# One core, the selective-scan stage of a six-stage model: states laid out tile by tile in half of the rounds, and rows of B and C brought by broadcast transfers

## What was changed

In the odd rounds (those whose driving term TensorE makes) the two states of a round are laid out tile by tile, (tile of 128 tokens, state, token) instead of (state, token): one product with 256 columns takes the place of two with 128, and the decays, the rows of C and the reading of the states in `y_sums` follow that order. The 24 products that spread the rows of B and C, and their 24 copies by ScalarE, are left out; `e_ssm` rows are written to a DRAM buffer instead and 16 broadcast transfers bring them to all partitions. ScalarE and VectorE take the channel tiles through the softplus in two halves, each with its logarithms before the next half's exponentials.

```diff
@@ -338,7 +338,7 @@
         e_wdt = ar.take(DI)
         e_ssm = ar.take(N)
         e_B = wbuf[:, 1, 0:8 * N]
-        e_diag = wbuf[:, 1, 8 * N:16 * N].rearrange("p (n i t) -> p n i t", n=8, i=NT)
+        e_diag = wbuf[:, 1, 8 * N:16 * N].rearrange("p (k i n t) -> p k i n t", k=4, i=NT, n=2)
         e_BT = ar.take(NT * NS, NT)
         e_dxT = ar.take(2 * N, 2)
         e_C = [hn[:, 0:8 * N], wbuf[:, 0, 0:8 * N]]
@@ -370,11 +370,13 @@
             by_pool = sum(i % STEPS in POOL_WEIGHS for i in range(j + 1))
             return by_pool, j + 1 - by_pool
 
-        e_row_at = {}
-
-        def e_rows_in(which, j):
-
-            return e_row_at[which, 2 * (j % STEPS) + 1]
+        ssm_rows = nc.dram_tensor("ssm_rows", (2 * NS, N), F32, kind="Internal").ap()
+
+        def by_tiles(v, n):
+            return v.rearrange("p (i n t) -> p i n t", i=NT, n=2)[:, :, n, :]
+
+        def in_tiles(v):
+            return v.rearrange("p (i t) -> p i t", i=NT)
 
         def e_by_pe(j):
             return j % 2 == 1
@@ -448,6 +450,7 @@
             eng.sem_inc(waits_passed, 1)
 
         rows_summed = sem("rows_summed")
+        ssm_out, scan_rows_in = sem("ssm_out"), [sem("scan_rows%d_in" % g) for g in range(4)]
         pe_inputs, diag_made, dx_turned, dxT_made = sem("pe_inputs"), sem("diag_made"), sem("dx_turned"), sem("dxT_made")
         y_taken, picked, inputs_made = sem("y_taken"), sem("picked"), sem("inputs_made")
 
@@ -1010,16 +1013,8 @@
                         mm = nc.tensor.transpose(ps[:, bank, P * i:P * (i + 1)], e_dx[:, c, P * i:P * (i + 1)], ident)
                     return mm
 
-                for g in range(NS // G):
-                    for which, first, n_rows in (("B", 0, 2), ("C", NS, 4)):
-                        for n in range(G * g, G * g + n_rows):
-                            group(ringS, lambda k: ps[:, k, :],
-                                  [(ident[0:S, RANK + first + n:RANK + first + n + 1].broadcast_to([S, P]), e_ssm[0:S, :])])
-                            e_row_at[which, n] = fillsS.n
-                    if g == 2:
-                        pe.wait_ge(delta_made, 1)
-                        ringS.fill(turned_inputs(0, ringS.claim(pe)))
-
+                pe.wait_ge(delta_made, 1)
+                ringS.fill(turned_inputs(0, ringS.claim(pe)))
                 all_emptied(ringS, ringV)
 
                 def project(c, tiles_of):
@@ -1039,9 +1034,9 @@
                     if j >= 3:
                         pe.wait_ge(h_made, j - 1)
                     for i in range(NT):
-                        for n in range(2):
-                            mm = nc.tensor.matmul(ps[:, 2 + n, P * i:P * (i + 1)], e_dxT[:, c % 2, P * i:P * (i + 1)],
-                                                  e_diag[:, m - 1 + n, i, :], start=True, stop=True)
+                        mm = nc.tensor.matmul(ps[:, 2 + i // 2, 2 * P * (i % 2):2 * P * (i % 2 + 1)],
+                                              e_dxT[:, c % 2, P * i:P * (i + 1)], flat(e_diag[:, m // 2, i, :, :]),
+                                              start=True, stop=True)
                     mm.then_inc(pe_inputs, 1)
 
                 def y_sums(j):
@@ -1062,8 +1057,12 @@
                     else:
                         pe.wait_ge(hc_dve, by_dve)
                     for n in range(2):
-                        mm = nc.tensor.matmul(ps[:, Y_BANK, :], ident, e_hC[:, 2 * (j % 4) + n, :],
-                                              start=(m == 0 and n == 0), stop=(m == STEPS - 1 and n == 1))
+                        if e_by_pe(j):
+                            out, state = in_tiles(ps[:, Y_BANK, :]), by_tiles(e_states(e_hC, j), n)
+                        else:
+                            out, state = ps[:, Y_BANK, :], e_hC[:, 2 * (j % 4) + n, :]
+                        mm = nc.tensor.matmul(out, ident, state, start=(m == 0 and n == 0),
+                                              stop=(m == STEPS - 1 and n == 1))
                     mm.then_inc(y_made, 1)
                     if m in (1, 2) and c:
                         project(c - 1, (m,))
@@ -1484,28 +1483,22 @@
                     act.wait_ge(dt_arg, p + 1)
                     nc.scalar.activation(e_pair(e_dx, p), e_pair(e_dA, p), ACT.Exp, scale=-1.0).then_inc(dt_exp, 1)
 
-                for p in range(4):
+                def arguments(p):
+
                     for c in (2 * p, 2 * p + 1):
                         from_bank(e_de[:, c, :], whole, ACT.Identity, bias=col("b_dt")[:, c:c + 1])
-                    if p:
+                    if p % 2:
                         small_exp(p - 1)
                     act.wait_ge(ringS.emptied, takes.n)
                     nc.scalar.activation(e_pair(e_dA, p), e_pair(e_de, p), ACT.Abs).then_inc(dt_arg, 1)
-                small_exp(3)
-                act.wait_ge(neg_a, 2)
-                nc.scalar.activation(e_ln_cut, e_cut, ACT.Ln, bias=1.0)
+                    if p % 2:
+                        small_exp(p)
+
                 def logs(p):
 
                     act.wait_ge(dt_cut, p + 1)
                     nc.scalar.activation(e_pair(e_hC, p), e_pair(e_dx, p), ACT.Square, scale=SQ_SCALE, bias=e_sq_bias)
                     nc.scalar.activation(e_pair(e_dA, p), e_pair(e_dA, p), ACT.Ln, bias=1.0).then_inc(dt_ln, 1)
-
-                def rows_of(g):
-
-                    for n in range(G * g, G * g + 2):
-                        from_bank(e_B[:, N * (n // 4 * 2 + n % 2):N * (n // 4 * 2 + n % 2 + 1)], whole, ACT.Copy)
-                    for n in range(G * g, G * (g + 1)):
-                        from_bank(e_C[n // 8][:, N * (n % 8):N * (n % 8 + 1)], whole, ACT.Copy)
 
                 def decays(j):
                     c, m = j // STEPS, j % STEPS
@@ -1521,20 +1514,25 @@
                             act.wait_ge(delta_made, c // 2 + 1)
                     for n in range(2):
                         a = NS * c + 2 * m + n
-                        out = e_kept_decay(j)[:, N * n:N * (n + 1)] if e_by_pe(j) else ps[:, n, :]
-                        ins = nc.scalar.activation(out, e_de[:, c, :], ACT.Exp, scale=e_negA[:, a:a + 1])
+                        if e_by_pe(j):
+                            out, delta = by_tiles(e_kept_decay(j), n), in_tiles(e_de[:, c, :])
+                        else:
+                            out, delta = ps[:, n, :], e_de[:, c, :]
+                        ins = nc.scalar.activation(out, delta, ACT.Exp, scale=e_negA[:, a:a + 1])
                     ins.then_inc(da_made, 1)
 
+                arguments(0)
+                arguments(1)
+                act.wait_ge(neg_a, 2)
+                nc.scalar.activation(e_ln_cut, e_cut, ACT.Ln, bias=1.0)
                 logs(0)
                 logs(1)
-                rows_of(0)
+                arguments(2)
+                arguments(3)
                 logs(2)
-                rows_of(1)
                 logs(3)
+                from_bank(e_dxT[:, 0, :], whole, ACT.Copy)
                 decays(0)
-                rows_of(2)
-                from_bank(e_dxT[:, 0, :], whole, ACT.Copy)
-                rows_of(3)
                 for j in range(1, 8 * STEPS):
                     decays(j)
                     c, m = j // STEPS, j % STEPS
@@ -1638,7 +1636,7 @@
                 pool.wait_ge(ringS.emptied, marks["BT"])
                 for m in range(1, STEPS, 2):
                     for n in (2 * m, 2 * m + 1):
-                        nc.gpsimd.tensor_tensor(e_diag[:, m - 1 + n % 2, :, :],
+                        nc.gpsimd.tensor_tensor(e_diag[:, m // 2, :, n % 2, :],
                                                 ident.rearrange("p (i t) -> p i t", i=1).broadcast_to([P, NT, P]),
                                                 e_BT[:, :, n:n + 1].broadcast_to([P, NT, P]), ALU.mult).then_inc(diag_made, 1)
 
@@ -1648,7 +1646,7 @@
                     if j < 4:
                         pool.wait_ge(delta_made, j + 1)
                     if j < STEPS:
-                        pool.wait_ge(ringS.emptied, e_rows_in("B", j))
+                        pool.wait_ge(scan_rows_in[j // 2], 64)
                     if j >= 4:
                         pool.wait_ge(h_made, j - 3)
                         pool.wait_ge(hc_pool, e_weighed(j - 4)[0])
@@ -1661,7 +1659,7 @@
 
                     pool.wait_ge(h_made, j + 1)
                     if j < STEPS:
-                        pool.wait_ge(ringS.emptied, e_rows_in("C", j))
+                        pool.wait_ge(scan_rows_in[j // 2], 64)
                     if j >= 4:
                         pool.wait_ge(y_made, j - 3)
                     nc.gpsimd.tensor_tensor(e_states(e_hC, j), e_states(e_h, j), e_rows_of("C", j),
@@ -2433,10 +2431,11 @@
                     link(V.tensor_tensor(u, z, e_pair(e_xv, p), ALU.mult))
                     V.memset(z.rearrange("p (b s) -> p b s", s=S)[:, :, 0:1], 1e28).then_inc(delta_made, 1)
 
-                for p in range(4):
-                    cut(p)
-                for p in range(4):
```

(19 more changed lines are left out.)

## The computation

```python
def _forward(x, W_in, conv_w, conv_b, W_x, W_dt, b_dt, A_log, D, W_out):
    xv = silu(causal_conv(x @ W_in) + conv_b)
    ssm = xv @ W_x
    dt_raw = ssm[..., :DT_RANK]                      # 32 columns
    Bp = ssm[..., DT_RANK:DT_RANK + D_STATE]         # 16 columns
    Cp = ssm[..., DT_RANK + D_STATE:]                # 16 columns
    delta = jax.nn.softplus(dt_raw @ W_dt + b_dt)
    A = -jnp.exp(A_log)
    dA = jnp.exp(delta[..., None] * A)
    dBx = delta[..., None] * Bp[:, :, None, :] * xv[..., None]
    _, h = jax.lax.associative_scan(comb, (dA, dBx), axis=1)   # h[t] = dA[t] h[t-1] + dBx[t]
    y = jnp.einsum('bldn,bln->bld', h, Cp)
    y = y + xv * D
    return y @ W_out
```

## The kernel as it stood

| what | before |
|---|---|
| time, median of 3 runs | 2333.87 us (2331.04 to 2336.32) |
| profiled execution: its own time | 2334.33 us |
| profiled execution: span | 2332.1 us |
| TensorE (PE) busy | 2045.5 us, 88% of the span |
| VectorE (DVE) busy | 1239.9 us, 53% |
| ScalarE (ACT) busy | 963.4 us, 41% |
| GpSimd (POOL) busy | 612.9 us, 26% |
| mean granted TensorE clock, share of full speed | 0.923 |
| fifth stage, first to last instruction | about 1799 to 2115 us of the span |
| the 64 rounds, first to last scan and sum | 1889.96 to 2102.8 us |

### One profiled run, no edit

One profiled execution on the slowest core, in us unless ns is written; L12 is line 12 of the kernel. 1 busy time (PEld: TensorE's weight loads), 2 busy tenths in 40 slices (PEclk: granted clock), 3 DMA queues, 4 the chain that ended last, 5 costly groups with the idle time before them and its releaser, 6 DMA issues.

```text
span 2332.1 us, 31061 instructions
## 1 busy us (share of the span) xinstructions
PE 2045.5 (88%) x12588; PEld 1204.2 (52%) x12588; DVE 1239.9 (53%) x2319; ACT 963.4 (41%) x1559; POOL 612.9 (26%) x260
## 2 busy tenths in 40 slices
PE   6989898988989898749889789679998999993896
PEld 3555454555555555324467567434444346562774
DVE  4555464545464545996454424332332469994464
ACT  3444444444453533425136446411112554441573
POOL 3163535344352620000010100000000328882001
PEclk9999999999999999879889999879998859996898
DMA  7020202202020202211268578745961000005795
GB/s 284 1 85 1 85 23 63 59 27 72 15 86 1 61 1 95 86 72 38 111 249 337 209 275 357 289 149 189 338 230 70 6 0 1 1 1 220 261 365 195
DMA packets 77452, 292.11 MB, mean 125 GB/s; under 512 B 6528, under 2 KB 37504, under 8 KB 64304
## 3 DMA queue, kind: packets, MB, share of 16 engines
q1 hardware_dynamic: 64496, 262.35, 30.4%
q10 hardware_dynamic: 10256, 19.40, 2.3%
q0 software_dynamic: 2560, 8.39, 1.1%
HBM read 275.18 MB, written 18.87 MB: 126 GB/s over the span
## 4 chain that ended last, share of the span: by engine, by line
PE 70%; DVE 9%; ACT 7%; DMA 6%; POOL 4%; issue 3%; SPq 1%; ACTq 0%; POOLq 0%; DVEq 0%
PE ps L481 35%; PE ps L764 10%; PE ps L1065 5%; ACT arena L1177 3%; PE ps L1043 3%; PE ps L916 3%; DMA wbuf<-in_ctxT 2%; PE ps L571 2%; PE ps L559 2%; PE ps L879 2%; PE ps L723 2%; POOL arena L1606 2%; DVE arena L1826 1%; PE ps L587 1%; PE ps L1028 1%
## 5 line engine op out<-in xcount | busy, mean ns | idle before, releaser
L481 PE MATMUL ps<-arena,wbuf 128*128 128x400 f16 (+2 forms) x1792 | 394.2, 373 | 11.5 <-issue 6.7
L481 PE MATMUL ps<-wbuf,arena 128*128 128x512 f16 (+2 forms) x1400 | 348.4, 404 | 5.2 <-DVE arena L1826 4.5
L481 PEld LDWEIGHTS ps<-arena,wbuf 128*128 128x128 f16 (+1 forms) x1792 | 192.4, 111 | 193.1 <-issue 89.4
L1606 POOL TENSOR_TENSOR arena<-arena,cols 128x1601 f32<-128x1601 f32 x64 | 181.4, 2856 | 355.4 <-DVE small L1863 354.8
L1826 DVE SCALAR_TENSOR_TENSOR arena<-ps,arena 128x512 f16<-128x512 f32 (+2 forms) x236 | 140.2, 631 | 225.2 <-ACT arena L1130 225.2
L481 PEld LDWEIGHTS ps<-wbuf,arena 128*128 128x128 f16 (+2 forms) x1400 | 147.4, 109 | 182.8 <-issue 40.7
L1826 DVE SCALAR_TENSOR_TENSOR wbuf<-ps,wbuf 128x400 f16<-128x400 f32 (+3 forms) x256 | 138.0, 576 | 175.8 <-ACT wbuf L1130 175.1
L1130 ACT ACTIVATE wbuf<-ps 128x400 f16<-128x400 f32 (+3 forms) x256 | 121.2, 510 | 197.9 <-PE ps L481 195.2
L1107 ACT ACTIVATE arena<-ps 128x512 f32<-128x512 f32 x136 | 86.7, 638 | 274.3 <-PE ps L481 162.2
L1130 ACT ACTIVATE arena<-ps 128x512 f16<-128x512 f32 (+2 forms) x236 | 117.8, 549 | 182.7 <-PE ps L481 182.6
L481 PE MATMUL ps<-arena 128*128 128x512 f16 (+3 forms) x736 | 182.9, 406 | 8.5 <-DVE arena L1971 6.8
(11 more groups left out here) (303 smaller groups left out, 3279.7 us busy)
## 6 DMA issues: line engine op xcount, KB each, us to landing
wbuf<-in_wC SPq DMA_DIRECT2D x20, 2052.0 KB, 7.6
wbuf<-in_wC SPq DMA_DIRECT2D x20, 2048.0 KB, 12.1
wbuf<-in_wF SPq DMA_DIRECT2D x15, 2048.0 KB, 8.8
wbuf<-in_ctx SPq DMA_DIRECT2D x48, 512.0 KB, 7.6
arena<-in_ctxT SPq DMA_DIRECT2D x24, 800.0 KB, 6.6
wbuf<-in_wF SPq DMA_DIRECT2D x15, 1024.0 KB, 9.9
wbuf<-in_wB SPq DMA_DIRECT2D x12, 1024.0 KB, 8.9
wbuf<-in_ctxT SPq DMA_DIRECT2D x14, 800.0 KB, 8.3
```

The lines of the kernel that those rows point to most:

```text
L481: mm = nc.tensor.matmul(out(bank), a, b, start=(k == 0), stop=(k == len(pairs) - 1))
L1606: nc.gpsimd.tensor_tensor(a_bias[:, p % 2, :], a_dist, col("slopes")[:, p:p + 1].broadcast_to([P, S2]), ALU.mult).then_inc(bias_made[p % 2 ...
```

## On the chip

Faster: a run takes 0.94% less time than it did.

The kernel after took 2312.3 us (median of 4 runs, 2311.4 to 2313.52) against 2335.03 us for the kernel before beside it: ratio 0.9906, 95% interval 0.9889 to 0.9923. Run again later on another occasion it took 2313.51 us against 2330.2 us, ratio 0.9927 (0.9914 to 0.9939). So it is faster by 17 to 23 us. (A ratio with its interval is not the quotient of the two medians beside it and can differ from it by some 0.0006.)

A forecast was written before the change was run, and what follows sets the result against it. The prediction took TensorE to bound the rounds, busy 70.00 of 70 us at full clock. Its sum was 2333.9 - 19.5 + 5 - 2.5 = 2317 us, with 2310 to 2325 us in 8 of 10 cases.

The forecast's parts named there:

- TensorE is the bound in the rounds, VectorE has room: In the rounds: TensorE busy for 70.00 of 70 us at full clock, VectorE for 64.57.
- The second scan comes 19.5 us earlier: Ahead of the rounds: the second scan starts near 1888.5 us instead of 1908, gaining 19.5 us.
- the first comes 5 us earlier: Ahead of the rounds: the first scan starts near 1885 us instead of 1889.96, about 5 us earlier.
- The clock gives back 5 us: Start of the rounds: TensorE, idle beforehand, enters at half clock for longer; 5 us allowed as loss.
- The rounds gain 2.5 us by products of 256 columns: Over 32 rounds: 8 records of 256 columns take 1.72 us instead of 1.78, gaining 2 us, perhaps 3.
- Time goes by columns: TensorE's products in the rounds: time follows columns, 512 columns taking 0.43 us a record.
- Everything behind shifts as it is: Behind the rounds: all work moves earlier unchanged, with no term in the sum.
- The transfers cost nothing: Ahead of the rounds: about 6 MB starts near 1848 us with over 15 us to spare, counted as nothing.

## Review

### Why the forecast of a faster kernel held, and which of its terms were off

The main cause: before, TensorE spread 24 rows of B and C over the partitions by products of its own (28 of their 48 records took 24.26 us, at half clock), and the second scan of the rounds waited 14.51 us for it to finish. With the rows brought by transfers, and neither the new layout nor the new softplus order, the kernel took 2316.54 us against 2330.67 (ratio 0.9933, interval 0.9916 to 0.9949), and the stretch from the transposes of `e_ssm` to the third `inputs` of the rounds fell from 74.31 to 60.36 us. That is 13.95 of the 17.5 us that this stretch gained in the whole change. The layout by tiles alone measured a ratio of 0.9999 (0.9989 to 1.0008), the softplus order alone 1.0013 (1.0004 to 1.0023), slightly slower.

The forecast was 2317 us; 2312.3 us was measured, with 2335.03 us for the kernel before beside it. Term by term:

- TensorE is the bound in the rounds, VectorE has room: right but for one place in each channel tile. After the change TensorE was busy for 169.53 of 170 us there, VectorE for 154.54; yet the first `inputs` of a tile starts 0.14 to 0.16 us behind the last scan of the tile before, in both kernels, so that there TensorE waits for VectorE.
- The second scan comes 19.5 us earlier, because the first comes 5 us earlier and nothing stands between them: the mechanism was right, the size too large. In the trace the second scan moved from 1908.03 to 1888.05 us, but 3.74 us of that lie ahead of the transposes of `e_ssm`, in work that the change does not touch. Counted from the transposes of `e_ssm` it is 62.26 to 46.02 us, 16.2 us gained. The step that was mis-sized is the first scan: 1.64 us earlier, not 5. VectorE's softplus passes do start 6.1 us earlier, but they take 29.3 us instead of 24.8. They were already nearly gapless before, with one wait of 1.77 us for ScalarE. Now a second one of them is stretched from 1.28 to 3.24 us beside a product of GpSimd (so it is with the transfers in either order), and the new order moves four short passes (2.5 us) in between and puts a wait of 2.37 us for ScalarE's logarithms between the halves.
- The clock gives back 5 us, since TensorE idles ahead of the rounds: wrong in sign. TensorE did idle (13.14 and 11.87 us) and the second `inputs` did run at half clock (3.70 us against 2.77), but the clock was full by the first sums, which took 3.70 us for 8 records against 5.47 before. From the second to the third `inputs` the kernel took 8.36 us instead of 9.62. This goes with the softplus order: with the transfers but the old order the same stretch took 10.7 and 10.9 us and the first sums 5.58 and 5.74, in both kernels of that kind, so that there 1.1 to 1.3 us were lost, with the forecast's sign and a quarter of its size at most. All three profiled executions with the transfers and the new order had 3.70 us for the first sums, and so had the kernel with the new order alone. In that one the later start of the rounds took the gain away again; together with the transfers the order shortened the stretch from the transposes of `e_ssm` to the third `inputs` by 3.4 to 3.7 us, of which 1.2 by an earlier first scan.
- The rounds gain 2.5 us by products of 256 columns: too much. It was 0.96 us between the same two marks in every pair of kernels with and without the layout. Time goes by columns, as was argued; 8 records took 1.73 us where 16 took 1.78. Every call of `inputs` gains some 0.06 us, 1.8 us for the 30 from the third on, where the sum took 2.5. But TensorE reaches the wait for VectorE at the start of each channel tile that much sooner, and the sums with the wait ahead of it take 3.65 to 3.68 us where they took 3.52 to 3.58: 0.8 us of it are waited away. That VectorE had room for the whole gain is the step that failed in this term.
- Everything behind shifts as it is: wrong, by 1.8 us in the profiled execution. Behind the rounds the router's 32 records took 6.99 us at half clock, 4.87 before. The clock does not fall earlier there: it fell once in either kernel some 13 or 14 us behind the start of the last 22 records of `project`, but before it came back to full for a part of the router's records, and with the layout it did not. The two kernels on one chip with and without the layout took 2313.51 and 2313.32 us, so that no gain by it can be measured.
- The transfers cost nothing: right. They landed before 1866 us, and no wait ahead of the rounds ends by one.

So the direction and the main cause stood, and that the number came near is in part luck. From the transposes of `e_ssm` on, the profiled executions differ by 16.7 us, where the forecast had 17.0, because the terms that missed offset each other: 3.3 us too much at the second scan and 1.5 us too much in the rounds, against 6.3 us too little for the clock (5 lost were allowed, 1.3 were gained), and 1.8 us given back behind. The rest of the difference of 20.4 us, 3.74 us, lies ahead, in no term of the forecast.

What stays open: why the clock is full at the first sums with the softplus in halves, why it does not come back for the router's records behind rounds of wider products, and what moves the start of the stage by up to 4 us. The first two were the same in every profiled execution, but no run varied TensorE's work there by itself.

### What to carry to other kernels

Where a stage begins with an engine still busy on preparations that another path could do, look for the first wait that names it (here the second scan, 14.51 us); moving that work to idle transfers was worth most of the whole gain (13.95 of 17.5 us ahead of the rounds), up to the next chain in line, which has to be added up pass by pass. An order of work that gains nothing while something else ends last can gain once that is gone: the softplus in halves changed the stretch from the transposes of `e_ssm` to the third `inputs` by +0.12 us with the row products in place and by -3.4 to -3.7 us without them. And the cost of these float32 products goes almost by their columns, so joining two of 128 into one of 256 saved only 3% of it (1.73 us instead of 1.78). The next engine in line can take back a part of so small a gain by its waits, and a shift of the clock elsewhere the rest.

### What the runs showed of the hardware

TensorE can be busy without a gap and still be granted half its clock. In these stretches of the kernel before (length, busy of PE, PEld, DVE, ACT, POOL with instructions, granted clock, DMA share, GB/s) it works almost only on products with 64 rows until 1903.5 us, at 0.50 (1.2 GHz), and from 1904.14 us on the first `inputs`, with 128 rows. Only behind 1908 us does the clock rise, with TensorE idle between two products. It is back at 0.50 by 1912 us, with TensorE busy, and full from 1918.5 us on:

```profile
1895.00:1900.00 5.00, 5.00 (x7) 1.88 (x7) 0.00 (x0) 1.75 (x3) 0.00 (x0) 0.50 0.00 0
...
1905.00:1908.00 3.00, 2.92 (x14) 2.63 (x13) 0.00 (x0) 2.75 (x5) 0.00 (x0) 0.50 0.00 0
1908.50:1911.50 3.00, 1.04 (x9) 1.07 (x10) 3.00 (x2) 0.00 (x0) 1.11 (x1) 1.00 0.02 5
1912.00:1918.00 6.00, 5.31 (x14) 3.20 (x14) 5.97 (x4) 3.04 (x5) 5.02 (x3) 0.50 0.00 0
1918.50:1920.00 1.50, 1.50 (x5) 0.62 (x4) 0.00 (x0) 1.50 (x3) 1.50 (x1) 1.00 0.00 0
```

The Trainium skill, "TensorE: Matmul & The Clock Gate", section "What's actually happening", says that a gate grants 1.2 or 2.4 GHz by how busy the engine has been of late. The two levels agree with the traces; the stretch from 1867.61 to 1903.5 us, busy throughout by the profile and at 0.50, does not agree with a rule by busy time alone, and the measurement decides.

The clock behind the rounds, around the router's 32 records, in the kernel before (they start at 2120.79 us) and then in the kernel after (2098.02 us). Before, a full stretch lies between two at half; after, there is none:

```profile
2116.50:2119.50 3.00, 3.00 (x15) 3.00 (x16) 2.74 (x6) 0.40 (x1) 0.00 (x0) 0.50 1.01 431
2120.00:2123.00 3.00, 2.22 (x21) 2.21 (x20) 1.03 (x4) 0.00 (x0) 0.00 (x0) 1.00 0.99 408
2123.50:2128.00 4.50, 2.16 (x11) 2.06 (x10) 2.23 (x19) 0.41 (x3) 0.00 (x0) 0.50 0.01 5
```

```profile
2095.50:2105.00 9.50, 8.47 (x39) 7.99 (x38) 2.96 (x8) 0.00 (x0) 0.00 (x0) 0.50 0.56 234
```

VectorE and GpSimd hold each other up. In the kernel after the second pass of the softplus over a pair of channel tiles took 1.28 us alone, and 3.25 us when GpSimd's product was under way; the product took 3.23 us where 2.35 us is its usual length in the rounds:

```profile
1856.56 1.28 DVE L2429 SCALAR_TENSOR_TENSOR arena<-arena,small 128x1024 f32<-128x1024 f32 x1
...
1861.66 3.25 DVE L2429 SCALAR_TENSOR_TENSOR arena<-arena,small 128x1024 f32<-128x1024 f32 x1
```

```profile
1860.60 3.23 POOL L1654 TENSOR_TENSOR arena<-arena,wbuf 128x1024 f32<-128x1024 f32 x1 [9.69 <-DVE arena L2432]
```

VectorE's pass, started at 1861.66, ends at 1864.91, 1.08 us behind the end of GpSimd's product (1863.83), that is nearly its own length later. The Trainium skill, "SBUF — State Buffer", section "Who interferes with whom", says that the two share a pair of ports under an exclusive lock, that a VectorE instruction with two inputs in SBUF contends with a GpSimd instruction that reads SBUF, and that one with at most one such input, outside VectorE's 2-port modes, does not. The trace agrees on both: the stretched pass has two inputs in SBUF, and scans with one input in PSUM stayed at 2.27 to 2.29 us beside GpSimd's products.
